# Half of the columns of a threshold search counted by ScalarE, and the last expert's output handled tile by tile

### Which function is being tuned?

```python
logits = xn @ router_weight.T + router_bias          # 8192 x 16
probs = softmax(logits)
_, idx = top_k(logits.T, 512)                        # per expert
h = gelu(xn[idx] @ fc1[e].T + fc1_bias[e])           # 512 x 2048
y = h @ fc2[e].T + fc2_bias[e]                       # 512 x 512
output[idx] += y * gates                             # all experts
output /= gate_sums                                  # where assigned
x = x + layernorm(output)
```

### What was edited?

In `choose`, VectorE first makes an integer copy of the last 512 columns of the scores, changed so that no column can equal a candidate. In 30 of the 31 steps VectorE counts only the first 512 columns, while ScalarE sums sign(candidate - score) over the other 512 into a second partial. TensorE adds both partials in one bank with two matmuls, the second against a matrix of -0.5, and the limit compared with is moved by the constant that this leaves. The last step counts all 1024 columns on VectorE as before.

In `experts`, for the last expert alone, the down matmuls of slices 12 to 15 are held back until all the up matmuls are issued, and are then done tile by tile, four slices to a tile. The buffer of the hidden slices gets four places in place of two. After that ScalarE normalises tiles 0 to 2, VectorE adds the residual one tile behind, GpSimd sends a tile's rows off one tile behind, and the last tile stays with VectorE.

```diff
@@ choose, ScalarE @@
+            for i in range(BITS - 1):
+                act.wait_ge(side_ready, i + 2)
+                    act.activation(side_junk[:], raised[:].bitcast(F32), ACT.Sign, bias=cand[:].bitcast(F32), scale=-1.0,
+                                   accum_out=side_part[:]).then_inc(side_counted, 1)
@@ choose, TensorE @@
+            def split_total(i):
+                pe.wait_ge(counted, i + 2)
+                pe.matmul(c.bank[5][:, 0:1], same[:], part[:], start=True, stop=False)
+                pe.wait_ge(side_counted, i + 1)
+                pe.matmul(c.bank[5][:, 0:1], minus_half[:], side_part[:], start=False, stop=True).then_inc(totalled, 1)
@@ choose, VectorE @@
+            dve.tensor_scalar(minus_half[:], same[:], -0.5, None, ALU.mult).then_inc(made, 1)
+            def raise_scores():
+                bits = score[:, MAIN:SEGLEN].bitcast(I32)
+                own.then(dve.tensor_scalar(sign[:], bits, 31, None, ALU.logical_shift_right))
+                own.then(dve.tensor_scalar(raised[:], bits, 1, None, ALU.bitwise_or))
+                dve.tensor_tensor(raised[:], raised[:], sign[:], ALU.bitwise_xor).then_inc(side_ready, 1)
             def step(i):
-                tally(ALU.is_ge, cand[:].bitcast(F32))
+                split = i < BITS - 1
+                tally(ALU.is_ge, cand[:].bitcast(F32), cols=MAIN if split else SEGLEN)
...
-                dve.tensor_scalar(take[:], total, CAP - 0.5, bit_f[:, 0:1], ALU.is_ge, ALU.mult).then_inc(own_sem, 1)
+                dve.tensor_scalar(take[:], total, CAP - 0.5 - (SEG * SIDE / 2 if split else 0), bit_f[:, 0:1], ALU.is_ge, ALU.mult).then_inc(own_sem, 1)
@@ experts, TensorE @@
-                        if f > 0:
+                        if f > 0 and not (final(e) and f > FT - HELD):
                             down(e, f - 1)
-                    down(e, FT - 1)
+                    if not final(e):
+                        down(e, FT - 1)
+                for t in range(CT) if final(e) else ():
+                    for f in range(FT - HELD, FT):
+                        down(e, f, (t,))
@@ experts, ScalarE, after the last pair @@
+            for t in range(CT - 1):
+                act.wait_ge(scaled, E + t)
+                act.activation(done[:, t], both[:, 1, t, PART:PART + D], ACT.Identity, bias=small[:, 7, t:t + 1],
+                               scale=small[:, 5, t:t + 1]).then_inc(normed, 1)
@@ experts, VectorE, last_rows @@
+                def residual(t):
+                    dve.wait_ge(normed, CT * e + t + 1)
+                    dve.tensor_tensor(done[:, t], done[:, t], both[:, j, t, 0:D], ALU.add).then_inc(summed, 1)
                 for t in range(CT):
                     add_share(e, j, t)
...
                     dve.bn_aggr(mv[:, t], six[:, t]).then_inc(stats, 1)
+                    if t > 0:
+                        residual(t - 1)
-                for t in range(CT):
-                    dve.wait_ge(scaled, e + t + 1)
-                    dve.tensor_scalar(done[:, t], ...)
-                    dve.tensor_tensor(done[:, t], done[:, t], both[:, j, t, 0:D], ALU.add).then_inc(summed, 1)
+                dve.wait_ge(scaled, E - 1 + CT)
+                dve.tensor_scalar(done[:, CT - 1], ...)
+                residual(CT - 1)
@@ experts, GpSimd, last_scalars @@
+                    if t == CT - 1:
+                        pool.tensor_tensor(one(5), one(4), c.minus_half[:, 0:1], ALU.pow).then_inc(scaled, 1)
+                    else:
+                        own.then(pool.tensor_tensor(one(5), one(4), c.minus_half[:, 0:1], ALU.pow))
+                        own.then(pool.tensor_tensor(one(6), mv[:, t, 0:1], one(5), ALU.mult))
+                        pool.tensor_scalar(one(7), one(6), -1.0, 0.0, ALU.mult, ALU.add).then_inc(scaled, 1)
+                    if t > 0:
+                        give(e, j, t - 1)
+                give(e, j, CT - 1)
```

More of the change, by code:

```diff
@@ L1103, in choose @@
         G = TILES // SEG
+        SIDE = 4 * P
+        MAIN = SEGLEN - SIDE
         prob = sb("c_prob", [P, TILES, E])
@@ L1115, in choose @@
         same, before = sb("c_same", [P, P], F16), sb("c_before", [P, P], F16)
+        raised, sign = sb("c_raised", [P, SIDE], I32), sb("c_sign", [P, SIDE], I32)
+        side_junk = sb("c_side_junk", [P, SIDE], BF16)
+        minus_half = sb("c_minus_half", [P, P], F16)
+        side_part = sb("c_side_part", [P, 1], F16)
         thr, cand, other, take, bit = (sb(f"c_{n}", [P, 1], I32) for n in ("thr", "cand", "other", "take", "bit"))
@@ L1120, in choose @@
         low_i = sb("c_low_i", [P, LO])
-        (iotas, high_made, highest, made, own_sem, loaded, shifted, exped, probs_ready, probs_out, pool_own, turned, counted, totalled, settled,
+        (side_counted, side_ready, iotas, high_made, highest, made, own_sem, loaded, probs_made, exped, probs_out, pool_own, turned, counted, totalled, settled,
          pos_ready, pos_turned) = sems(
-            nc, ctx, *["c_" + n for n in "iotas high_made highest made own loaded shifted exped probs_ready probs_out pool_own turned counted "
+            nc, ctx, *["c_" + n for n in "side_counted side_ready iotas high_made highest made own loaded probs_made exped probs_out pool_own turned counted "
                        "totalled settled pos_ready pos_turned".split()])
@@ L1142, in _ @@
                     sp.dma_start(c.w2n[rows, q], w2v[0, q, part]).then_inc(c.w2_in[q], 16)
-            sp.wait_ge(probs_ready, 1)
+            sp.wait_ge(probs_made, 2)
             by_tile = c.rows.ap()[:, 0, D:PART].rearrange("(j g p) e -> p g j e", g=G, p=P)
@@ L1171, in _ @@
             pool.wait_ge(highest, 1)
-            pool.tensor_tensor(prob[:], logits, row[:].unsqueeze(2).to_broadcast([P, TILES, E]), ALU.subtract).then_inc(shifted, 1)
+            pool.tensor_tensor(prob[:], logits, row[:].unsqueeze(2).to_broadcast([P, TILES, E]), ALU.subtract).then_inc(probs_made, 1)
             pool.wait_ge(exped, 1)
@@ L1180, in _ @@
             own.then(pool.tensor_tensor(row[:], row[:], minus_one[:], ALU.pow))
-            pool.tensor_tensor(prob[:], prob[:], row[:].unsqueeze(2).to_broadcast([P, TILES, E]), ALU.mult).then_inc(probs_ready, 1)
+            pool.tensor_tensor(prob[:], prob[:], row[:].unsqueeze(2).to_broadcast([P, TILES, E]), ALU.mult).then_inc(probs_made, 1)
         @block.scalar
@@ L1187, in _ @@
                 act.copy(score[:, h * half:(h + 1) * half], c.bank[h][:]).then_inc(settled, 1)
-            act.wait_ge(shifted, 1)
+            act.wait_ge(probs_made, 1)
             act.activation(prob[:], prob[:], ACT.Exp).then_inc(exped, 1)
+            for i in range(BITS - 1):
+                act.wait_ge(side_ready, i + 2)
+                with nc.allow_low_precision(reason="whole numbers up to 512"):
+                    act.activation(side_junk[:], raised[:].bitcast(F32), ACT.Sign, bias=cand[:].bitcast(F32), scale=-1.0,
+                                   accum_out=side_part[:]).then_inc(side_counted, 1)
             act.wait_ge(turned, 2)
@@ L1199, in _ @@
             ins.then_inc(turned, 1)
-            pe.wait_ge(made, 2)
+            pe.wait_ge(made, 3)
+            def split_total(i):
[3 more added lines that the diff above has]
+                pe.matmul(c.bank[5][:, 0:1], minus_half[:], side_part[:], start=False, stop=True).then_inc(totalled, 1)
             def total(n, matrix):
@@ L1206, in _ @@
             total(1, same)
-            for n in range(2, BITS + 2):
-                total(n, same)
+            for i in range(BITS - 1):
+                split_total(i)
+            total(BITS + 1, same)
             total(BITS + 2, same)
@@ L1231, in _, with tally @@
             dve.scalar_tensor_tensor(before[:], diff[:], float(P), same[:], ALU.is_gt, ALU.mult).then_inc(made, 1)
-            def tally(op, against, out=junk, of=score):
-                dve.tensor_scalar(out[:], of[:], against, 0.0, op, ALU.add, accum_out=part[:]).then_inc(counted, 1)
+            dve.tensor_scalar(minus_half[:], same[:], -0.5, None, ALU.mult).then_inc(made, 1)
+            def tally(op, against, out=junk, cols=SEGLEN):
+                dve.tensor_scalar(out[:, 0:cols], score[:, 0:cols], against, 0.0, op, ALU.add, accum_out=part[:]
+                                  ).then_inc(counted, 1)
+            def raise_scores():
[3 more added lines that the diff above has]
+                dve.tensor_tensor(raised[:], raised[:], sign[:], ALU.bitwise_xor).then_inc(side_ready, 1)
             dve.wait_ge(settled, 2)
             tally(ALU.is_ge, 0.0)
+            raise_scores()
             dve.wait_ge(totalled, 1)
             own.then(dve.tensor_scalar(thr[:], total, CAP - 0.5, -1.0, ALU.is_lt, ALU.mult))
-            own.then(dve.tensor_tensor(cand[:], thr[:], bit[:], ALU.bitwise_xor))
+            dve.tensor_tensor(cand[:], thr[:], bit[:], ALU.bitwise_xor).then_inc(side_ready, 1)
+            dve.wait_ge(side_ready, 2)
             base = own.n
-            BIT_STEPS = 6
+            BIT_STEPS = 5
```

(43 more changed lines are left out.)

### What did one profiled run look like?

How to read it: one execution, slowest core, us unless ns; L and a number is a source line. 1 busy time by engine, 2 the same in 40 slices (tenths; PEclk the granted TensorE clock), 3 DMA queues, 4 the chain that set the end, 5 groups by cost and what they waited for, 6 DMA issues and landing times.

```text
span 2309.6 us, 33288 instructions
## 1 busy us (share of the span) xinstructions
PE 2148.6 (93%) x10719; PEld 1736.6 (75%) x10719; DVE 1635.2 (71%) x3057; ACT 979.6 (42%) x1607; POOL 1099.2 (48%) x1336
## 2 busy tenths in 40 slices
PE   8989999999999018999999999999999999999996
PEld 5667777777787006888888888888888888888885
DVE  6745555454555786777787787878878778777775
ACT  5643333323231103454544544544545544545442
POOL 5645756566665504154363363353463453453423
PEclk9989999999999558999999999999999999999998
DMA  9652525353432706688697796786787877877870
GB/s 296 188 161 94 187 98 183 110 171 122 159 112 92 139 8 136 116 177 165 135 184 158 136 188 153 137 187 153 147 176 160 152 161 159 158 162 152 165 148 37
DMA packets 372457, 341.78 MB, mean 148 GB/s; under 512 B 33824, under 2 KB 298032, under 8 KB 371280
## 3 DMA queue, kind: packets, MB, share of 16 engines
q1 hardware_dynamic: 342352, 254.62, 50.7%
q0 software_dynamic: 27136, 84.41, 12.1%
q10 hardware_dynamic: 2816, 0.80, 0.2%
HBM read 237.92 MB, written 101.83 MB: 147 GB/s over the span
## 4 chain that ended last, share of the span: by engine, by line
PE 61%; DVE 1%; issue 0%; DMA 0%; POOL 0%; ACT 0%; POOLq 0%; DVEq 0%
PE bank L1388 60%; PE bank L1416 1%; PE bank L1381 0%; DMA e_xe<-xn,e_idx 0%; POOL out_dram L1756 0%; DVE e_both L1592 0%; DVE e_six L1618 0%; DVE e_hot_hi L1537 0%; DVE e_done L1627 0%; POOL e_xe L1783 0%; DVE e_done L1624 0%; DVE e_hot_tok L1544 0%; DVE e_hot_lo L1540 0%; DVE e_xet L1643 0%; DVE e_blocks_out L1553 0%
## 5 line engine op out<-in xcount | busy, mean ns | idle before, releaser
L1388 PE MATMUL bank<-e_w,e_hr 128*128 128x512 f32 x3072 | 739.0, 390 | 0.0
L1388 PE MATMUL bank<-e_xet,e_w 128*128 128x512 f32 x3072 | 735.4, 389 | 1.7 <-DVE e_xet L1643 1.7
L1388 PEld LDWEIGHTS bank<-e_xet,e_w 128*128 128x128 f32 x3072 | 576.6, 188 | 121.6 <-issue 1.9
L1388 PEld LDWEIGHTS bank<-e_w,e_hr 128*128 128x128 f32 x3072 | 574.6, 188 | 118.5
L1458 ACT ACTIVATE e_h<-bank,b 128x512 f32<-128x512 f32 x256 | 176.5, 689 | 707.2 <-issue 493.1
L1520 DVE TENSOR_TENSOR e_hr<-e_h,e_hr 128x512 fp32r<-128x512 f32 x256 | 176.6, 690 | 301.7 <-ACT e_hr L1460 301.5
L830 PE MATMUL bank<-m_xt,w_in 128*128 128x512 f32 x1536 | 366.3, 394 | 1.4 <-DVE m_xt L1018 1.4
L1708 POOL DMA_INDIRECT e_xe<-xn,e_idx_part x240 | 276.1, 1151 | 139.7 <-issue 80.4
L830 PEld LDWEIGHTS bank<-m_xt,w_in 128*128 128x128 f32 x1536 | 286.6, 189 | 60.3 <-DVE m_xt L1018 1.8
L1727 POOL DMA_INDIRECT rows<-e_both,e_idx_acc x60 | 61.2, 1020 | 348.2 <-DVE e_both L1592 339.0
L830 PE MATMUL bank<-w_out,m_yr 128*128 128x512 f32 x768 | 187.4, 396 | 0.0
(11 more groups left out here) (276 smaller groups left out, 2307.6 us busy)
## 6 DMA issues: line engine op xcount, KB each, us to landing
w1n<-in_L_ffn_fc_weight_dram SPq DMA_DIRECT2D x256, 256.0 KB, 7.0
w2n<-in_L_ffn_fc_weight_dram SPq DMA_DIRECT2D x256, 256.0 KB, 7.9
xg<-in_L_attn_x_dram SPq DMA_DIRECT2D x32, 1024.0 KB, 8.8
rows<-m_zero SPq DMA_DIRECT2D x16, 1056.0 KB, 8.5
out_dram<-m_v SPq DMA_DIRECT2D x16, 1024.0 KB, 4.3
rows<-m_v SPq DMA_DIRECT2D x16, 1024.0 KB, 6.5
xn<-m_xn SPq DMA_DIRECT2D x16, 1024.0 KB, 5.3
toep<-decay SPq DMA_DIRECT2D x32, 276.0 KB, 7.1
```

The source lines that it names most:

```text
L1388: ins = pe.matmul(bank, w, m, start=first_mm and n == 0, stop=last_mm and n == len(ops) - 1)
```

### How long did it take before?

| | |
|---|---|
| median of 3 runs | 2310.21 us (2309.15 to 2310.89) |
| the profiled execution's own time | 2311.42 us |
| its span | 2309.6 us |
| PE busy | 2148.6 us (93%) |
| DVE busy | 1635.2 us (71%) |
| ACT busy | 979.6 us (42%) |
| POOL busy | 1099.2 us (48%) |
| the search in `choose`, first count to last | 770.3 to 836.7 us from the span's start |
| last matmul of the program begun and done | about 2292.1 us |

### Did it help?

Run time went down by 0.64%.

The changed kernel took 2295.08 us (median of 4 runs, 2291.61 to 2297.12) against 2309.68 us before (median of 4, 2307.93 to 2310.89): a ratio of 0.9936, 95% interval 0.9923 to 0.995, or 14.6 us less. The profiled execution took 2296.95 us, its span is 2294.4 us (before 2311.42 and 2309.6 us).

A forecast was written before the change was run, and what follows sets the result against it. The prediction took the VectorE-paced search in choose and the tail behind the last matmul, TensorE nearly idle in both, as wholly on the path to the end: 2310.2 - 8.3 - 5.1, about 2297 us; forecast 2297.0 us, range 2292.0 to 2301.5.

The forecast's parts named there:

- Both stretches lie whole on the path to the end, and their gains add up: Search in choose and tail behind the last matmul: both wholly on the path to the end, giving 8.3 and 5.1 us.
- A step takes 1.7 us: Search loop in choose: a step takes about 1.7 us, 0.33 us less than before, or 10 us over 30 steps.
- ScalarE comes last: Search step in choose: VectorE's partial is ready at about 0.8 us, ScalarE's sum only at about 0.95 us.
- The work ahead of the loop costs 1.6 us: Choose, before the loop: VectorE's three added operations on 512 columns and the -0.5 matrix cost about 1.6 us.
- Holding back the matmuls costs TensorE 0.5 us: Last expert's down matmuls: TensorE loses about 0.5 us, as slice 15 waits for its weights and its hidden tail.
- The last store is issued 5.1 us earlier: Tail behind the last matmul: last store issued at about 2298.0 us, 5.1 us earlier, with the same landing behind it.
- What the tail's gain consists of: Last expert's tail: three tiles are through while TensorE still works on the fourth, instead of VectorE's four in a row.
- The way to slower, a slow read-out or a table load in every step: Search step: ScalarE's accumulating Sign takes 2 us, each step grows 0.7 us, kernel about 2328 us; slower given 0.03.

### Why was the prediction right, and which terms were off?

The forecast was 2297.0 us, faster, in a range of 2292.0 to 2301.5 us; the kernel took 2295.08 us against 2309.68 us before. The main cause of the gain is the search for each expert's threshold, a chain of 31 steps that the experts wait for: with VectorE counting 512 columns and ScalarE the other 512, a step takes 1.54 us in place of 2.03 us (medians), and the stage from the first operation of choose to the first of experts 74.8 us in place of 87.0 us. With the search changed alone the kernel took 2298.2 us against 2310.9 us. The rest is the tail behind the last matmul: with that alone changed it took 2306.6 us against the same 2310.9 us.

- **Both stretches lie whole on the path to the end, and their gains add up.** Right. Search and tail changed one at a time gave 12.7 and 4.3 us; in the traces the touched stretches are 12.2 and 4.2 us shorter in the full change. The prediction had 8.3 us for the search and 5.1 us for the tail: one 3.9 us too small, the other 0.9 us too large. That their sum, 13.4 us, lies 1.2 us from the measured 14.6 us is in part luck. The two stretches became 16.5 us shorter, and the profiled run after lost 1.3 us again in code that the change doesn't touch.
- **A step takes 1.7 us.** Too long, and the largest miss. The term that was too large is ScalarE's sum, put at 0.95 us: up to 0.81 us for the activation and an estimate of 0.2 to 0.25 us for the read-out, which laid end to end would be 1.0 us and more. Measured, the 512 columns took 0.72 us and the read-out (0.19 us) began 0.63 us after the start, so that the two overlap and the sum was there after 0.82 us, 0.05 us behind VectorE's partial (put at 0.8 us, measured 0.77 us). That is 0.13 us of the 0.16 us by which the step was too long, and 0.16 us over 30 steps are about 4.8 us. The part of the step that doesn't shrink was right: 0.7 us from the last matmul's start to the next count. The Trainium skill, "ScalarE: Activation LUTs", section "What ACT_TABLE_LOAD costs", gives an activation with a per-partition bias as 280 ns + 0.833 ns for each column, which makes an estimated 600, 707 and 813 ns for 384, 512 and 640 columns; the traces of the three splits agree within 16 ns, with 615, 722 and 828 ns.
- **ScalarE comes last.** Only by a hair: an estimated 0.03 us of the step, from VectorE's count, which grew by 0.13 us with 128 columns more, and the step, which grew by 0.10 us. With 384 columns on ScalarE the step was 1.64 us, with 640 it was 1.65 us. At 512 the two engines meet, and 128 columns moved to either side cost 0.1 us of every step.
- **The work ahead of the loop costs 1.6 us.** The number nearly, its parts not: from the first operation of choose to the first count of the loop it was 1.8 us more (8.62 us in place of 6.80 us). Up to the first threshold VectorE took 2.5 us more, as one new operation took 1.36 us where a like one took 0.42 us and the exclusive-or on 512 columns took 1.10 us, both while GpSimd added up the probabilities. But the first candidate, a 128x1 exclusive-or that took 0.87 us beside GpSimd before, now took 0.17 us, which gave 0.7 us back. That the two cancel so far is luck. The cause of the long operations is read from the times at which they overlap.
- **One step of the loop is long, and longer after.** Not foreseen. While GpSimd multiplies the probabilities, VectorE's next small operation with two inputs ends only when GpSimd's does: that step took 0.72 us more than its neighbours before and 1.35 us more after. So the loop's 30 steps came out 14.1 us shorter (61.73 to 47.66 us), not 14.7 us.
- **Holding back the matmuls costs TensorE 0.5 us.** It cost 0.7 to 0.8 us, and the two waits that were named are in the trace: TensorE's weight loads stand still for 0.47 us until the weights of slice 15 are there and for 0.54 us until its hidden tail is. Part of these 1.0 us passes under matmuls that still run.
- **The last store is issued 5.1 us earlier.** It was 4.2 us. Besides TensorE's 0.2 to 0.3 us, the way from the last bank to the last store was put at 5.3 us and is 5.98 us. The term that was too small is the scale of the last tile, put at 1 to 1.5 us: from the last statistics (2283.77 us) to the end of the scale (2285.77 us) it is 2.0 us. GpSimd came to it 1.15 us late, since the store of tile 1 held it until 2284.88 us. The other terms came out about as forecast: normalise and add 1.27 us (put at 1.25 us), and from the end of the last residual to the last store 0.81 us, where the forecast had no term by name but its sum leaves 0.9 to 1.4 us.
- **What the tail's gain consists of.** The prediction had three tiles through while TensorE still works on the fourth. Two were; the third tile's residual ended at 2284.90 us, 2.9 us behind the last matmul (2281.97 us), though still ahead of the last tile's. With the matmuls in the old order but ScalarE normalising, the stretch from the first up matmul to the last store was 1421.5 us, as before (1421.4); with the matmuls held back but VectorE normalising and GpSimd storing all four tiles at the end 1419.4 us; with both 1417.2 us. Holding back lets three tiles' statistics run under TensorE's last work. Only then has VectorE gaps for the residuals of the tiles that ScalarE has normalised; in the old order of the matmuls they push the last tile's add from 2.9 to 5.05 us behind the last matmul.
- **The way to slower, a slow read-out or a table load in every step.** Neither came. The read-out is 0.19 us, and the trace of the changed kernel has four table loads as before, none of them at the Sign.

What stays open: why the start of choose falls anywhere between 763.6 and 766.9 us with the same code. In the three traces compared the differences are there already at 160 us, where one and the same operation of the mixer starts at 159.90, 160.65 and 157.35 us; their cause is not shown. Scatter of this size can hide 2 us of the tail in whole times. The costs of GpSimd's overlap with VectorE were read from the traces; no kernel took that overlap away.

### What carries over to other kernels?

In a serial loop, halve the one long operation between two engines, and balance them by when both partials are ready, read-outs included: here 128 columns to either side cost 0.1 us of every step. At a kernel's end, first make the producer finish its outputs one after another so that consumers work beside it; here handing work to an idle engine brought nothing while all results came within about 2 us. And where whole times spread by more than an effect, cut the traces at fixed marks and compare stretches.

### What did the runs show of the hardware?

- **VectorE and GpSimd can hold each other up until an operation ends.** VectorE's smallest exclusive-or (0.15 us in other steps) took 1.53 us and ended as GpSimd's did:

```profile
786.60 1.93 POOL L1187 TENSOR_TENSOR c_prob<-c_prob,c_row 128x1024 f32<-128x1024 f32 x1
...
787.01 1.53 DVE L1280 TENSOR_TENSOR c_thr<-c_thr,c_take 128x1 int32<-128x1 int32 x1
```

GpSimd's operation ends at 788.53 us and VectorE's at 788.54 us. Before the change it was the same pair, with 0.87 us, VectorE's ending at 787.26 us and GpSimd's at 787.24 us:

```profile
785.31 1.93 POOL L1181 TENSOR_TENSOR c_prob<-c_prob,c_row 128x1024 f32<-128x1024 f32 x1
...
786.39 0.87 DVE L1250 TENSOR_TENSOR c_thr<-c_thr,c_take 128x1 int32<-128x1 int32 x1
```

VectorE's count, with one input and a sum, ran beside it at its usual 0.75 us. It goes the other way too: in the tail GpSimd's addition of 128x1, 0.20 us elsewhere, took 0.54 us behind a residual of VectorE and ended with it, at 2278.95 and 2278.91 us:

```profile
2278.25 0.66 DVE L1658 TENSOR_TENSOR e_done<-e_done,e_both 128x512 f32<-128x512 f32 x1
2278.41 0.54 POOL L1819 TENSOR_TENSOR e_small<-e_small,e_mv 128x1 f32<-128x1 f32 x1 [1.27 <-DVE e_mv L1665]
```

The Trainium skill, "SBUF — State Buffer", section "Who interferes with whom", calls the port pair that VectorE and GpSimd share an exclusive lock, and says that a VectorE instruction with two SBUF inputs contends with a GpSimd instruction that reads SBUF. The three pairs above agree. But not every operation of GpSimd that reads SBUF holds VectorE up: beside its power of 128x64 values, which ran for 10.58 us, VectorE's exclusive-or took its usual 0.15 us:

```profile
775.95 10.58 POOL L1186 TENSOR_TENSOR c_row<-c_row,c_minus_one 128x64 f32<-128x64 f32 x1
...
777.75 0.15 DVE L1280 TENSOR_TENSOR c_thr<-c_thr,c_take 128x1 int32<-128x1 int32 x1
```

The faster step didn't shorten the wait beside the multiplication: VectorE came to it 0.41 us into GpSimd's operation in place of 1.08 us, and so waited longer.

- **A sum of 512 signs on ScalarE costs 0.1 us beyond the activation.** The read-out is 188 ns and overlaps the activation's end, so the sum is there 0.82 us after the start. On VectorE a count of 512 columns takes 0.75 us with a read of 0.09 us.
- **The last residual and the store behind it.** From the end of VectorE's residual (2287.14 us) to the record of the indirect store that waited for it (2287.95 us) 0.81 us pass; between stores whose data were there it is 0.3 us.
